# First cross attention: two accumulators in one PSUM bank, four score banks, and later turning of the probabilities

## The edit

The weighted values and the output projection of a tile now write the two halves of one bank, so weighting tile i waits until tile i-1 has been added to x. The bank that is freed makes the fourth of four score banks, two for each tile in turn; the scores of tile i wait until the whole of tile i-2 is capped. The probabilities of a tile are turned and its values weighted one step later than before (three and four steps behind), and the projection of tile i-5 moves to the top of the step, behind the scores; that of the last tile comes after the last step. The block-diagonal values get a third buffer.

```diff
-        out_bank = ctx.enter_context(nc.psum_tensor("c0_out", [P, 2, BANK], F32))
+        out_bank = ctx.enter_context(nc.psum_tensor("c0_out", [P, BANK], F32))
-        score = ctx.enter_context(nc.psum_tensor("c0_score", [P, 3, BANK], F32))
-        score_of = lambda i, h: score[:, (i * KT + h) % 3, :]
-        o_half = lambda i: out_bank[:, 0, 0:D].rearrange("p (k q) -> p k q", k=KT)
-        w_half = lambda i: out_bank[:, 1, 0:D]
+        score = ctx.enter_context(nc.psum_tensor("c0_score", [P, 2, KT, BANK], F32))
+        score_of = lambda i, h: score[:, i % 2, h, :]
+        o_half = out_bank[:, 0:D].rearrange("p (k q) -> p k q", k=KT)
+        w_half = out_bank[:, D:2 * D]
-        RING = 4
+        RING, VALUES = 4, 3
-        vblk = sb("vblk", [P, 2, PAIRS, 2 * HD])
+        vblk = sb("vblk", [P, VALUES, PAIRS, 2 * HD])
...
             def scores(i):
                 for h in range(KT):
-                    after(pe, capped, i * KT + h - 2)
+                    after(pe, capped, (i - 2) * KT + h + 1)
...
             def weighted(i):
                 pe.wait_ge(p_kept, i + 1)
                 pe.wait_ge(v_kept, i // TB + 1)
-                after(pe, o_kept, i)
+                after(pe, x_done, i)
...
             def project_out(i):
                 pe.wait_ge(o_kept, i + 1)
-                after(pe, x_done, i)
...
             for i in range(STEPS):
                 if tile(i + 1):
                     scores(i + 1)
-                if tile(i - 2):
-                    turn_probs(i - 2)
+                if tile(i - 5):
+                    project_out(i - 5)
+                if tile(i - 3):
+                    turn_probs(i - 3)
...
-                if tile(i - 3):
-                    weighted(i - 3)
                 if tile(i - 4):
-                    project_out(i - 4)
+                    weighted(i - 4)
...
+            project_out(NT - 1)
...
         # ScalarE, in its loop over i
-                if tile(i - 2):
-                    keep_turned(i - 2)
+                if tile(i - 3):
+                    keep_turned(i - 3)
...
-                if tile(i - 3):
-                    keep_weighted(i - 3)
+                if tile(i - 4):
+                    keep_weighted(i - 4)
...
             def keep_value(c):
                 dve.wait_ge(v_done, c + 1)
-                after(dve, o_done, (c - 1) * TB)
+                after(dve, o_done, (c + 1 - VALUES) * TB)
```

More of the change, by code:

```diff
@@ L1036, in weighted @@
                 pe.wait_ge(v_kept, i // TB + 1)
-                after(pe, o_kept, i)
+                after(pe, x_done, i)
                 for n in range(PAIRS):
                     r = 2 * HD * (n % 4)
-                    last = pe.matmul(o_half(i)[r:r + 2 * HD, n // 4, :], vblk[:, i // TB % 2, n, :], probT[:, i % 2, n, :], start=True, stop=True)
+                    last = pe.matmul(o_half[r:r + 2 * HD, n // 4, :], vblk[:, i // TB % VALUES, n, :], probT[:, i % 2, n, :], start=True, stop=True)
                 last.then_inc(o_done, 1)
@@ L1044, in project_out @@
                 pe.wait_ge(o_kept, i + 1)
-                after(pe, x_done, i)
                 for k in range(KT):
-                    last = pe.matmul(w_half(i), oT[:, i % 2, k, :], wT[:, 3, k, :], start=k == 0, stop=k == KT - 1)
+                    last = pe.matmul(w_half, oT[:, i % 2, k, :], wT[:, 3, k, :], start=k == 0, stop=k == KT - 1)
                 last.then_inc(w_done, 1)
@@ L1116, in keep_weighted @@
                 after(act, w_done, i - 1)
-                act.activation(oT[:, i % 2], o_half(i), ACT.Copy).then_inc(o_kept, 1)
+                act.activation(oT[:, i % 2], o_half, ACT.Copy).then_inc(o_kept, 1)
             norm.scalar_rows(0)
@@ L1184, in keep_value @@
                 dve.wait_ge(v_done, c + 1)
-                after(dve, o_done, (c - 1) * TB)
-                dve.tensor_tensor(vblk[:, c % 2], seq_bank[:, 0:D].rearrange("p (n c) -> p n c", n=PAIRS),
+                after(dve, o_done, (c + 1 - VALUES) * TB)
+                dve.tensor_tensor(vblk[:, c % VALUES], seq_bank[:, 0:D].rearrange("p (n c) -> p n c", n=PAIRS),
                                   head_of_key[:, :].unsqueeze(1).broadcast_to([P, PAIRS, 2 * HD]), ALU.mult).then_inc(v_kept, 1)
@@ L1190, in add_to_x @@
                 dve.wait_ge(w_done, i + 1)
-                dve.tensor_tensor(g.x[:, i, :], w_half(i), g.x[:, i, :], ALU.add).then_inc(x_done, 1)
+                dve.tensor_tensor(g.x[:, i, :], w_half, g.x[:, i, :], ALU.add).then_inc(x_done, 1)
             keep_value(0)
```

## What the kernel has to compute

```python
def _L0_xattn_ref(q, k, v, mask, Wq, Wk, Wv, Wo):
    HEADS, D_MODEL = 16, 256
    D_K = D_MODEL // HEADS
    def proj(x, W):
        return (x @ W.T).reshape(b, -1, HEADS, D_K).transpose(0, 2, 1, 3)
    qh, kh, vh = (proj(q, Wq), proj(k, Wk), proj(v, Wv))
    att = jnp.einsum('bhqd,bhkd->bhqk', qh, kh) / jnp.sqrt(jnp.float32(D_K))
    att = jnp.where(mask, NEG, att)
    att = jax.nn.softmax(att, axis=-1)
    out = jnp.einsum('bhqk,bhkd->bhqd', att, vh)
    out = out.transpose(0, 2, 1, 3).reshape(b, -1, D_MODEL)
    return out @ Wo.T

x = x + _L0_attn_ref(_layernorm(x, axis=-1), ...)
x = x + _L0_xattn_ref(_layernorm(x, axis=-1), ctx_1024, ctx_1024, mask, ...)
x = x + _L0_ffn_ref(_layernorm(x, axis=-1), ...)      # its routing begins beside the cross attention
```

## Baseline

| | |
|---|---|
| profiled execution | 2311.8 us, span 2310.0 us |
| share of the span busy | TensorE 92%, VectorE 50%, ScalarE 42%, GpSimd 29% |
| first scores of the stage to the last of its additions to x | 225.6 to 493.8 us |
| scores (TensorE, 128x512) | 128 x 592 ns (median) |
| capping (VectorE, 128x512) | 64 x 678 ns (median) |
| output projection (TensorE, 128x256) | 128 x 379 ns (median) |

### Its profile

One profiled execution on the slowest core, in us unless ns is written; L12 is line 12 of the kernel. 1 busy time (PEld: TensorE's weight loads), 2 busy tenths in 40 slices (PEclk: granted clock), 3 DMA queues, 4 the chain that ended last, 5 costly groups with the idle time before them and its releaser, 6 DMA issues. The chain is left out here.

```text
span 2310.0 us, 41195 instructions
## 1 busy us (share of the span) xinstructions
PE 2117.5 (92%) x13504; PEld 1720.6 (74%) x13505; DVE 1158.6 (50%) x3298; ACT 974.6 (42%) x1907; POOL 660.7 (29%) x889
## 2 busy tenths in 40 slices
PE   7997898779999789999999799899999999999998
PEld 5664455468988556666666478689899999999997
DVE  4543787665444477777765254354222222232255
ACT  2221564333444345555555223311455655555310
POOL 1111777662601234444422112217100000000063
PEclk9997999889999869999998799899999999999999
DMA  9960000034223322222221100095111111111033
GB/s 252 381 230 1 1 1 25 22 98 121 74 71 90 85 93 93 93 93 93 93 75 38 57 4 5 2 234 176 51 35 34 36 34 34 36 35 35 28 115 101
DMA packets 207095, 183.45 MB, mean 79 GB/s; under 512 B 99754, under 2 KB 175338, under 8 KB 206826
## 3 DMA queue, kind: packets, MB, share of 16 engines
q1 hardware_dynamic: 191706, 145.34, 21.5%
q0 software_dynamic: 12288, 33.57, 4.7%
q10 hardware_dynamic: 2960, 2.75, 0.5%
HBM read 73.34 MB, written 74.19 MB: 64 GB/s over the span
## 5 line engine op out<-in xcount | busy, mean ns | idle before, releaser
L2590 DVE CUSTOM_DVE_ANT_0 a_s_ps<-a_s_ps,a_causal 128x512 f32<-128x512 f32 (+3 forms) x512 | 242.2, 512 | 124.3 <-PE a_s_ps L2380 122.0
L2513 ACT ACTIVATE a_prob<-a_st_ps 128x512 f32<-128x512 f32 (+1 forms) x384 | 197.2, 526 | 204.2 <-PE a_st_ps L2396 198.7
L2027 PE MATMUL e_up_ps<-e_xT,e_ring 128*128 128x128 f32 x2272 | 278.3, 276 | 4.1 <-DVE e_xT L1525 4.1
L2027 PEld LDWEIGHTS e_up_ps<-e_xT,e_ring 128*128 128x128 f32 x2272 | 272.0, 193 | 8.1 <-DVE e_xT L1525 4.5
L1982 POOL DMA_INDIRECT e_wgu<-slots_y,slot x64 | 61.1, 955 | 603.7 <-DMA slots_y<-e_y 559.1
L2057 ACT ACTIVATE e_ring<-e_wgu 128x512 f32 (+2 forms) x355 | 180.7, 531 | 83.5 <-PE e_up_ps L2027 81.8
L2062 ACT ACTIVATE e_hT<-e_up_ps 128x512 f32<-128x512 f32 x103 | 61.5, 597 | 347.3 <-PE e_y_ps L2037 339.8
L2172 DVE COPY e_y<-e_y_ps 128x256 f32<-128x256 f32 x71 | 30.2, 425 | 347.0 <-PE e_y_ps L2037 347.0
L2037 PE MATMUL e_y_ps<-e_wd,e_hT 128*128 x852 | 195.7, 379 | 0.0
L2396 PE MATMUL a_st_ps<-rf_qs,a_ks 128*128 128x512 f32 (+3 forms) x512 | 181.2, 398 | 4.6 <-DMA rf_qs<-a_m_lo 3.2
L2304 POOL TENSOR_SCALAR_AFFINE_SELECT a_prob<-a_prob 128x256 f32<-128x256 f32 x256 | 98.0, 407 | 292.5 <-ACT a_prob L2513 292.4
(11 more groups left out here) (451 smaller groups left out, 3937.8 us busy)
## 6 DMA issues: line engine op xcount, KB each, us to landing
slots_x<-zero_row SPq DMA_DIRECT2D x4, 8448.0 KB, 50.5
e_xin<-slots_x SPq DMA_DIRECT2D x142, 128.0 KB
rf_qs<-late_w SPq DMA_DIRECT2D x128, 128.0 KB, 2.3
a_ks<-late_w SPq DMA_DIRECT2D x120, 128.0 KB, 2.3
slots_x<-e_y SPq DMA_DIRECT2D x71, 128.0 KB
slots_y<-e_y SPq DMA_DIRECT2D x71, 128.0 KB, 1.7
e_wgu<-in_L_ffn_wg SPq DMA_DIRECT2D x32, 172.0 KB, 11.1
e_wgu<-in_L_ffn_wu SPq DMA_DIRECT2D x32, 172.0 KB, 11.3
```

What stands on the lines that cost most here:

```text
L2027: last = pe.matmul(up_ps[:, j, bank, (first + n) * P:(first + n + 1) * P], weights, xT[:, j, k * P:(k + 1) * P], start=k == 0, stop=k == K ...
L2513: act.activation(prob[:, n % 2, u // 3, (u % 3) * BANK:(u % 3) * BANK + cols], st_ps[:, u % 2, 0:cols], ACT.Exp).then_inc(exp_done, 1)
L2590: last = dve.tensor_tensor_reduce(s_ps[:, u % 2, off:off + cols], s_ps[:, u % 2, off:off + cols], causal[:, S - cols:], 1.0, -3.0e38, ALU. ...
```

## On the chip

The edit cost 1.0% of the run time.

The changed kernel takes 2328.5 us (median of 10 runs, 2323.21 to 2335.64 us) and the kernel before 2304.75 us (10 runs, 2295.94 to 2312.68 us). The ratio is 1.0101, with a 95% interval from 1.0081 to 1.0121: about 1% slower. The profiled execution of the changed kernel took 2342.17 us, which is above every timed run, so lengths from its trace are on the high side: its stage grew by 26.9 us where the medians differ by 23.75 us.

A forecast was written before the change was run, and what follows sets the result against it. TensorE was taken to bound the stage's first half, VectorE 440 to 466 us. Of 35.4 us of waits about 11 us were taken off; 60% of 24 us gave 15 us, plus 1 us clock, less 3 us end: 13 us, so 2299 us (2287 to 2311).

The forecast's parts named there:

- TensorE sets the pace in the first half, VectorE later.: Stage: TensorE limits 290 to 330 us, at most 2 us to win; VectorE sets the pace from 440 to 466 us.
- Two waits of TensorE: Stage: TensorE's waits for capping (17.8 us) and normalised probabilities (17.6 us), 35.4 us together, are loosened by the change.
- The failed step: Stage: of the remaining 24 us of TensorE's two waits, 60% counted as gain, 15 us.
- The strongest way to the other side: Stage: VectorE's addition and TensorE lock once a step, 0.5 us in 32 steps; 2318 us; slower by over 0.5%: 0.09.
- the strongest rival: Stage, from the experiments: in the shared bank weighting waits for the addition, 11.1 us on TensorE; no chance given.
- neither rival: Stage, from the experiments: the shared bank's wait, or the later turning lengthening the pipeline, explains the loss; no chances given.
- The clock would give back 1 us.: Granted clock: a better clock may return another 1 us.
- The end would be 3 us longer.: End of stage: pipeline a step longer, last projection (1.03 us) behind logits, then addition (0.42 us); 3 us with waits.

## Review

### Why the prediction was wrong

The main cause: the change moves the output projection of a tile from the end of a step to the next step, behind the scores of another tile, while VectorE's program still adds that tile to x before it takes the maxima of the current one. VectorE stood 67.9 us before that addition instead of 13.6 us. With this move alone, in the kernel before, the kernel took 2340.57 us against 2305.17 us. The whole change took 2328.5 us against 2304.75 us.

**TensorE sets the pace in the first half, VectorE later.** This reading of the profile before was right, but it was used as if the coupling there would stay. From 290 to 330 us TensorE had been busy 38.03 of 40 us; I gave the change at most 2 us to win there, and none to lose. It lost: 36.00 us busy, with 240 matmuls instead of 267. TensorE was full because its partners were ready when it asked. Over the stage, once VectorE's maxima came late, so did GpSimd's subtraction, and ScalarE waited 40.6 us for it before its exponentials instead of 11.7 us; TensorE then waited for what ScalarE does behind them, the normalised rows (10.2 us, 2.5 us before) and columns (9.5 us, 0.1 us or less before).

**Two waits of TensorE, 17.8 us for VectorE's capping and 17.6 us for GpSimd's normalised probabilities, would mostly go.** They did go: the first fell to 0.3 us, and the second to none in the list. The mechanism was right, and what the banks are worth can be seen. With the bank arrangement put back (three score banks, separate output banks) and the rest of the change kept, the kernel took 2338.37 us, about 10 us more than with it. But a removed wait is a gain only if no other takes its place.

**The failed step: of 24 us, 60% would come back, "since the shared bank and the later projection bring a new wait".** That discount, 9 us, and 3 us for the end of the stage were the only price of the later projection in the sum, and the discount was taken from no row. In its place the runs showed 35.4 us for the later projection alone, in the kernel before, and in the changed kernel 16.2 us that came back when the addition was put behind the maxima and the projection ahead of the scores. VectorE's wait before the addition grew by 54.3 us, and GpSimd's for the maxima by 31.2 us. It could have been worked out from the profile before: the projection of a tile moved behind four score matmuls of 592 ns (about 1.9 us as they overlap), in the next step. VectorE's order is cap, add, maxima. So in every step in which TensorE is behind, the maxima wait for TensorE to finish the next scores and the projection, and the subtraction (1.90 us), the exponentials (1.06 us) and the copies that ScalarE makes for TensorE wait with them. The maxima do not need that addition; only TensorE's weighting does, later in the step, and only in the changed kernel. The Trainium skill says in "PSUM — Partial Sum Buffer", section "Engine vs sequencer instructions", that the queues of ScalarE, VectorE and GpSimd are strict first-in, first-out. The trace agrees: VectorE had capped a tile at 307.7 us and started its maxima only at 312.78 us, behind an addition that waited 4.75 us.

**The strongest way to the other side.** I named this lock of VectorE's addition and TensorE, at 0.5 us in each of 32 steps, with 2318 us; to slower by over 0.5%, which came, I gave 0.09. The kind was right and the size was not: VectorE's wait before the addition was 67.9 us in 25 of the steps, 2.7 us each, and the time was 2328.5 us. I also named only the two engines in it, and not the maxima that stand behind the addition. (The forecast counted from 2312.42 us, the median of three executions; over ten it is 2304.75 us, so the change was forecast to take 13 us less and took 23.75 us more.)

**The test of this cause.** With the addition put behind the maxima, the changed kernel took 2315.86 us, 12.6 us less; the same reordering in the kernel before changed nothing (2303.35 against 2307.52 us, ratio 0.999 with an interval from 0.9969 to 1.0011). With the projection put ahead of the scores it took 2318.76 us, and with both 2312.27 us; VectorE's wait was 48.9, 43.1 and 32.1 us. The addition behind the maxima does not undo all of it, since the sums and shares then stand behind the addition: GpSimd's wait for the shares rose from 16.9 to 35.2 us. The shared bank was the strongest rival. It does bring a wait, 11.1 us on TensorE, which takes the other half of the bank only when VectorE has read the first. But the kernel with only the projection moved has no shared bank and is the slowest of all by its median (2340.57 us), and the same kernel with the later turning and the third value buffer added took 2338.37 us, so neither rival is needed for the loss. The shared bank without the fourth score bank was not run. The Trainium skill, "PSUM — Partial Sum Buffer", section "PSUM bank collisions raise a hardware error", says that two different engines at the same bank and the same 32 partitions at the same time are an error, also at different addresses in it. By that, the wait cannot be left out with both accumulators in one bank. No run here shows it.

**The clock would give back 1 us.** It went the other way. The granted clock, which is either 2.4 or 1.2 GHz, fell on average from 0.92 to 0.87 of full in the loop and from 0.86 to 0.68 at the end, and TensorE was busy 15.6 us longer with the same work: of the 26.9 us by which the stage grew in the traces, 15.6 are slower matmuls, 9.9 are idle time, and 1.4 are logits that before come just behind the stage. In one step four score matmuls took 3.45 us at a granted clock of 0.50, where they take 1.88 us at the full clock; between 298 and 308 us, just before it, TensorE had stood 0.96 and 0.68 us. The Trainium skill, "TensorE: Matmul & The Clock Gate", section "Part 1: The HAM clock gate", says that the throttled state is the default and that activity releases it. The two traces agree in direction: TensorE stood 9.9 us longer in the stage and the clock was lower. The sum of the idle time does not set the clock alone, though. In the loop of the kernel with only the projection moved TensorE stood 59.1 us at a clock of 0.90, in that of the changed kernel 48.1 us at 0.87. Which gaps cost the clock was not tested.

**The end would be 3 us longer.** It was 9.9 us longer: 37.7 against 27.8 us from the last capping. The last projection does come behind the logits, as forecast, but the longer pipeline also leaves more work behind the last capping (192 matmuls instead of 171), and TensorE does it at a clock of 0.68 instead of 0.86. With both moves made, the loop was 238.9 us, no longer than the 240.4 us of before, and the end still 36.9 us; in the traces this is where that kernel loses, and by the medians it is 4.8 us slower (ratio 1.0025, 1.0009 to 1.0042). How this splits between the later turning and the shared bank stays open. The traces, one each, give an end of 30.8 us with neither and 33.4 us with the later turning alone; with both it is 37.7 us in the changed kernel, but 33.3 us when the addition is put behind the maxima.

### What to carry to other kernels

Before a producer is moved later in one engine's program, look up in the other engine's program what stands behind its consumer. An engine that waits in its order for a result nobody needs soon holds everything after it, so try to move the consumer too, behind the work that others wait for. When waits are counted as gain, count for each moved instruction the wait that it makes at its reader; and look at TensorE's granted clock beside its idle time, since here the lower clock cost more (15.6 us) than the new idle time (9.9 us).

### What the runs showed that I had not expected

A move that removes and adds no work, one projection from the end of a step to the top of the next, cost 35.4 us by the medians (2340.57 against 2305.17 us), about as much as all the projections of the stage take on TensorE (37.7 us busy in the profile before). And more than half of the growth of the stage in the trace of the changed kernel, 15.6 of 26.9 us, was not idle time of TensorE but its own matmuls at the lower clock. With both moves made, TensorE even stood 1.1 us less in the stage than in the kernel before, and the stage was still 7.6 us longer, mostly by matmuls at a clock of 0.90 in the loop and 0.72 at the end instead of 0.92 and 0.86.
